# Graph attention kernel: tile numbers packed four to a register word, destination rows broadcast by DMA instead of by TensorE

## The edit

Tile numbers (below 64) are packed four to a 24-bit word when the kernel starts; TensorE and VectorE load words, eight for a half of 31 visits, and unpack each number with a shift and a mask in registers. The destination rows are stored once to HBM as bf16 rows; for each half of a superblock the SP queue loads them broadcast over the 128 partitions (31 x 128 bf16 on each), and the transposed one-hot is made from that tile in SBUF instead of from a PSUM bank. The spreading matmuls and the cast that fed them go.

```diff
+PACK = 4
+NWORD = -(-HG // PACK)
+TBITS = 6
...
+            rdall = sb("rdall", [P, 2, HG * P], BF16)
...
+            def tile_of(eng, words, u):
+                word = eng.snap(words[u // PACK], min_val=0, max_val=(1 << TBITS * PACK) - 1)
+                low = word >> (TBITS * (u % PACK)) if u % PACK else word
+                return nc.s_assert_within(low & ((1 << TBITS) - 1), 0, NT - 1,
+                                          skip_runtime_bounds_check_because="a word holds numbers of tiles")
...
+                    def load_rd(order, m_sb, q, used):
+                        if used is not None:
+                            sp.wait_ge(s["hot_t_made"], used)
+                            sp.wait_ge(s["rd_spread"], 16 * order)
+                        sp.dma_start(rdall[:, q, :],
+                                     rdrows[bass.ds(m_sb * G + q * HG, HG), :].rearrange("v e -> (v e)")
+                                     .partition_broadcast(P)).then_inc(s["rd_spread"], 16)
...
-                    tiles = [pe.alloc_register(f"tile{k}") for k in range(HG)]
+                    words = [pe.alloc_register(f"word{k}") for k in range(NWORD)]
...
-                    def spread(B, bi, q, hn):
-                        b0, n = BATCH[bi]
-
-                        pe.wait_ge(s["hot_t_made"], B if bi >= 2 else B - bi + 1)
-                        for k in range(n):
-                            last = t.matmul(banks[bi % 2][:, k * P:(k + 1) * P],
-                                            identb[:, bass.ds(q * HG + b0 + k, 1)].broadcast_to([P, P]),
-                                            rdb[:, hn, :], start=True, stop=True)
-                        last.then_inc(s["spread"], 1)
-
                     def pick(B, bi, taken=None):
                         b0, n = BATCH[bi]
+                        tiles = [pe.snap(tile_of(pe, words, b0 + k)) for k in range(n)]
                         pe.wait_ge(s["hot_t_made"], B + 2)
...
-                            tile = pe.snap(tiles[b0 + k], min_val=0, max_val=NT - 1)
...
-                            t.load(tiles, ntile[0:1, bass.ds(nxt + q * HG, HG)])
                             for bi, (b0, n) in enumerate(BATCH):
...
-                                spread(B, bi, q, 1 - h)
...
+                                if bi == 0:
+                                    t.load(words, ntile[0:1, bass.ds(nxt + q * NWORD, NWORD)])
...
-                    VR = 4 * (-(-HG // 8))
-                    tiles = [dve.alloc_register(f"vtile{k}") for k in range(VR)]
+                    VR = NWORD // 2
+                    words = [dve.alloc_register(f"vword{k}") for k in range(NWORD)]
...
-                        dve.wait_ge(s["spread"], B + 1)
-
+                        b0, n = BATCH[bi]
+                        if bi == 0:
+                            dve.wait_ge(s["rd_spread"], 16 * (order + 1))
                         dve.wait_ge(s["d_picked"], B if bi >= 2 else B - bi + 1)
-                        v.tensor_scalar(hot_t[:, bi % 2, 0:n * P], banks[bi % 2][:, 0:n * P],
+                        v.tensor_scalar(hot_t[:, bi % 2, 0:n * P], rdall[:, bass.ds(q, 1), b0 * P:(b0 + n) * P],
                                         iota_col[:, :], None, ALU.is_equal).then_inc(s["hot_t_made"], 1)
...
-                                if u % VR == 0:
-                                    some = min(VR, HG - u)
-                                    v.load(tiles[0:some], ntile[0:1, bass.ds(first + q * HG + u, some)])
+                                if u % (VR * PACK) == 0:
+                                    w0 = u // PACK
+                                    v.load(words[w0:w0 + VR], ntile[0:1, bass.ds((2 * pr + h) * 2 * NWORD + q * NWORD + w0, VR)])
+                                tile = dve.snap(tile_of(dve, words, u))
```

More of the change, by code:

```diff
@@ L23 @@
 NV = NSB * G
+PACK = 4
+NWORD = -(-HG // PACK)
+TBITS = 6
+assert NT <= 1 << TBITS and TBITS * PACK <= 24
 BIG = 2.0 ** 100
@@ L74, in build @@
     struct = nc.dram_tensor("struct", (NV, NFIELD * P), FP32).ap()
+    rdrows = nc.dram_tensor("rdrows", (NV, P), BF16).ap()
     tirows = nc.dram_tensor("tirows", (NV, L * P), FP32).ap()
     perv = nc.dram_tensor("perv", (2, NV), FP32).ap()
-    perv_i = nc.dram_tensor("perv_i", (1, NV), INT32).ap()
+    packed = nc.dram_tensor("packed", (1, NSB * 2 * NWORD), INT32).ap()
     ctx = ExitStack()
@@ L104, in build @@
         carry_not = sb("carry_not", [P, NSB])
-        ntile = sb("ntile", [1, NV + G], INT32)
+        ntile = sb("ntile", [1, (NSB + 1) * 2 * NWORD], INT32)
         wx = sb("wx", [P, L, WXW])
@@ L132, in build @@
             pv = sb("pv", [NSB, 3, G])
-            pvi = sb("pvi", [NSB, G], INT32)
+            pvw = sb("pvw", [NSB, 2, NWORD])
+            pvi = sb("pvi", [NSB, 2, NWORD], INT32)
+            rdnar = sb("rdnar", [G, HS, P], BF16)
             rowv = sb("rowv", [G, 3, NSB])
@@ L191, in _ @@
                             sp.dma_start(rows[:, :, f * P:(f + 1) * P], a[n][:, :, :]).then_inc(masks_stored, 16)
+                        sp.dma_start(rdrows[hh * HS * G:(hh + 1) * HS * G, :].rearrange("(s r) f -> r s f", r=G),
+                                     rdnar[:, :, :]).then_inc(masks_stored, 16)
                     sp.wait_ge(row_made, 1)
@@ L194, in _ @@
                         sp.dma_start(perv[f, :].rearrange("(s r) -> s r", r=G), pv[:, f + 1, :]).then_inc(row_stored, 16)
-                    sp.dma_start(perv_i[0, :].rearrange("(s r) -> s r", r=G), pvi[:, :]).then_inc(row_stored, 16)
+                    sp.dma_start(packed[0, :].rearrange("(s w) -> s w", w=2 * NWORD),
+                                 pvi[:, :, :].rearrange("s q w -> s (q w)")).then_inc(row_stored, 16)
                     sp.wait_ge(row_stored, 48)
-                    sp.dma_start(ntile[:, 0:NV], perv_i).then_inc(row_back, 16)
+                    sp.dma_start(ntile[:, 0:NSB * 2 * NWORD], packed).then_inc(row_back, 16)
                     sp.wait_ge(row_back, 16)
-                    sp.wait_ge(masks_stored, 16 * 10)
+                    sp.wait_ge(masks_stored, 16 * 12)
                 @block.gpsimd
@@ L214, in _ @@
                                             base=0, pattern=[[-1, P]], channel_multiplier=1).then_inc(consts_made, 1)
-                    nc.gpsimd.memset(ntile[:, NV:NV + G], 0)
+                    nc.gpsimd.memset(ntile[:, NSB * 2 * NWORD:(NSB + 1) * 2 * NWORD], 0)
                     nc.gpsimd.memset(zeros[:, :], 0.0).then_inc(consts_made, 1)
@@ L256, in _ @@
                         if hh:
-                            dve.wait_ge(masks_stored, 80)
+                            dve.wait_ge(masks_stored, 96)
                             dve.wait_ge(columns_turned, NB)
@@ L267, in _ @@
                         link(v.tensor_scalar(a["rd"][:, :, :], a["tmp"][:, :, :], -1.0, None, ALU.add))
+                        link(v.tensor_copy(rdnar[:, :, :], a["rd"][:, :, :]))
                         for n, off in (("rf", 0), ("rb", 2)):
@@ L305, in _ @@
                     link(v.tensor_copy(pv[:, :, :], banks[5][0:NSB, 0:3 * G].rearrange("p (f g) -> p f g", f=3)))
-                    v.tensor_copy(pvi[:, :], pv[:, 0, :]).then_inc(row_made, 1)
+                    halves = pv[:, 0, :].rearrange("s (q v) -> s q v", q=2)
+                    link(v.tensor_copy(pvw[:, :, :], halves[:, :, 0::PACK]))
+                    for k in range(1, PACK):
+                        some = len(range(k, HG, PACK))
+                        link(v.scalar_tensor_tensor(pvw[:, :, 0:some], halves[:, :, k::PACK], float(1 << TBITS * k),
+                                                    pvw[:, :, 0:some], ALU.mult, ALU.add))
+                    v.tensor_copy(pvi[:, :, :], pvw[:, :, :]).then_inc(row_made, 1)
                     dve.wait_ge(weights_loaded, 16 * (3 * L + 3))
@@ L355, in build @@
             cvs = sb("cvs", [G, 2], INT32)
-            rdb = sb("rdb", [P, 2, P], BF16)
+            rdall = sb("rdall", [P, 2, HG * P], BF16)
             hot_t = sb("hot_t", [P, 2, 4 * P], BF16)
@@ L390, in build @@
             names = ["x_loaded", "nodes_ready", "x_staged", "x_turned", "x_turned_kept", "h_made", "h_kept", "h_ready",
-                     "table_stored", "struct_used", "slots_free", "index_staged", "rd_rows", "spread", "hot_t_made",
+                     "table_stored", "struct_used", "slots_free", "index_staged", "rd_spread", "hot_t_made",
                      "d_picked", "dve_links", "logits_cols", "logits_rows", "prefix_max", "tails_row", "carry_row",
@@ L414, in build @@
             DLAYER = (NSB + 1) * DSB
+            RLAYER = (NSB + 1) * 2
+            def tile_of(eng, words, u):
[3 more added lines that the diff above has]
+                                          skip_runtime_bounds_check_because="a word holds numbers of tiles")
             assert NBT % 2 == 0 and NBT == EPS_ * NGRP // 2
@@ L497, in store_ti, with next_rd @@
```

(63 more changed lines are left out.)

## The program it belongs to

```python
def layer(h_in, p):
    Wl, asl, adl, Wel, ael, bl, gl, bel = p
    h = h_in @ Wl
    a = (h @ asl)[src_f] + (h @ adl)[dst_f] + ea_f @ (Wel @ ael)
    a = jnp.where(a > 0, a, 0.2 * a)
    m = jax.ops.segment_max(a, dst_f, num_segments=n)
    ea = jnp.exp(a - m[dst_f])
    denom = jax.ops.segment_sum(ea, dst_f, num_segments=n)
    alpha = ea / denom[dst_f]
    out = jax.ops.segment_sum(h[src_f] * alpha[:, None], dst_f, num_segments=n) + bl
    ...  # normalised over the features, scaled by gl, shifted by bel
h, _ = jax.lax.scan(layer, x, (W, att_src, ...))
x = _layernorm(x + h)
```

## Where the time went without the edit

| | |
|---|---|
| median of the timed runs | 7210.86 us (7210.02, 7210.86, 7227.2) |
| span of the profiled execution | 7210.9 us |
| busy: TensorE, weight loads, VectorE, ScalarE, GpSimd | 59%, 50%, 54%, 27%, 67% |
| gathers on GpSimd (L588), 4836 | 4575.7 us busy, 946 ns each |
| sums on TensorE (L789), 9672 matmuls | 2369.3 us busy |
| accumulation on VectorE (L1164), 4836 | 1412.8 us busy |
| one-hot on VectorE (L1169), 4836 | 1365.2 us busy |
| spreading on TensorE (L719), 5022 matmuls | 729.6 us busy |
| transposed one-hot on VectorE (L1017), 1296 | 943.2 us busy, 728 ns each |
| DMA moved | 482.89 MB, mean 67 GB/s |

### Profiler output for the unedited kernel

The page is one execution under the profiler, slowest core; times in us unless marked ns, Lnnn a source line. Parts: engine busy times, 40 slices in busy tenths (PEclk is TensorE's granted clock), DMA queues, the critical chain, the costliest instruction groups (busy, mean ns, idle before and its releaser), DMA issues.

```text
span 7210.9 us, 140835 instructions
## 1 busy us (share of the span) xinstructions
PE 4218.4 (59%) x25874; PEld 3578.7 (50%) x25875; DVE 3926.4 (54%) x13919; ACT 1926.2 (27%) x6043; POOL 4809.7 (67%) x5100
## 2 busy tenths in 40 slices
PE   0667777777767644556555555553555655655652
PEld 0666666666666433444444444442444544444441
DVE  4145555555555563555555555554555655655556
ACT  0233333333333312223223223221232232222222
POOL 2476666666666725777777777744777777777762
PEclk9666666666666655666666666665666666666665
DMA  1433333333333202222222222211222222222221
GB/s 53 119 99 99 101 99 101 99 102 99 98 102 100 56 7 54 57 56 58 57 56 58 56 56 58 56 33 34 56 58 56 57 58 56 56 58 56 57 52 36
DMA packets 270914, 482.89 MB, mean 67 GB/s; under 512 B 117877, under 2 KB 158730, under 8 KB 270651
## 3 DMA queue, kind: packets, MB, share of 16 engines
q0 software_dynamic: 163488, 326.43, 19.9%
q1 hardware_dynamic: 105575, 151.78, 7.0%
q10 hardware_dynamic: 1588, 2.40, 0.1%
HBM read 455.77 MB, written 24.41 MB: 67 GB/s over the span
## 4 chain that ended last, share of the span: by engine, by line
POOL 42%; issue 23%; PE 19%; DVE 7%; DVEq 3%; ACT 1%; DMA 1%; ACTq 0%; POOLq 0%; SPq 0%
POOL ring L588 42%; PE bank L789 7%; PE bank L668 5%; PE bank L677 3%; DVEq L1157 2%; DVE hot L1169 2%; PE bank L719 2%; PE bank L700 1%; DVE nodes L1164 1%; PE bank L731 1%; ACT ring L913 1%; DVE nodes L1218 1%; DMA table<-hbuf 0%; DVE nodes L1216 0%; DVE stats L995 0%
## 5 line engine op out<-in xcount | busy, mean ns | idle before, releaser
L588 POOL DMA_INDIRECT ring<-table,ixs x4836 | 4575.7, 946 | 1723.8 <-issue 1521.0
L789 PE MATMUL bank<-ring,hot 128*128 x9672 | 2369.3, 399 | 575.5 <-DVE nodes L1164 321.1
L1164 DVE TENSOR_TENSOR nodes<-nodes,bank 128x134 f32 x4836 | 1412.8, 292 | 2125.1 <-PE bank L789 1629.7
L789 PEld LDWEIGHTS bank<-ring,hot 128*128 128x128 f32 x9672 | 1905.3, 273 | 886.5 <-issue 835.9
L913 ACT ACTIVATE ring<-ring,wcol x4836 | 1456.7, 390 | 137.2 <-DVE ring L1138 132.0
L1169 DVE TENSOR_SCALAR hot<-iota_row,rdcol 128x128 f32<-128x128 f32 x4836 | 1365.2, 303 | 67.8 <-DVE nodes L1149 38.0
L719 PE MATMUL bank<-rdb,identb 128*128 128x128 bf16 x5022 | 729.6, 266 | 1095.6 <-issue 1095.6
L719 PEld LDWEIGHTS bank<-rdb,identb 128*128 x5022 | 492.3, 116 | 1183.3 <-issue 1109.1
L1017 DVE TENSOR_SCALAR hot_t<-bank,iota_col 128x512 bf16<-128x512 f32 (+1 forms) x1296 | 943.2, 728 | 171.7 <-PE bank L719 164.0
L902 ACT ACTIVATE wrow<-diff 62x128 f32<-62x128 f32 x78 | 24.1, 309 | 3421.9 <-DVE diff L1126 3421.9
L731 PEld LDWEIGHTS bank<-dsplit,hot_t 128*128 128x128 bf16 x5022 | 457.2, 111 | 154.0 <-issue 34.0
(11 more groups left out here) (170 smaller groups left out, 1828.6 us busy)
## 6 DMA issues: line engine op xcount, KB each, us to landing
ea<-in_edge_attr SPq DMA_DIRECT2D x197, 512.0 KB
ring<-table,ixs POOLq DMA_INDIRECT x4836
strow<-struct SPq DMA_DIRECT2D x80, 155.0 KB
table<-hbuf SPq DMA_DIRECT2D x3, 3185.0 KB, 18.4
tirow<-tirows SPq DMA_DIRECT2D x54, 93.0 KB
tnat<-tcol SPq DMA_DIRECT2D x195, 12.0 KB
out<-nodes SPq DMA_DIRECT2D x6, 448.0 KB
flags<-perv SPq DMA_DIRECT2D x160, 0.2 KB
```

Source lines behind the costliest of these rows:

```text
L588: p.indirect_dma_start(ring[:, h * G + k, 0:ROW], None, table, bass.IndirectOffsetOnAxis(ixs[:, h, k:k + 1], 0))\
L789: t.matmul(visit_sum(u), hot[:, u % 8, :], ring[:, bass.ds(h * G + q * HG + u, 1), :], start=True, stop=True)\
L1164: v.tensor_tensor(own, own, visit_sum(u), ALU.add)\
```

## On the chip

The edit saved 3.0% of the run time.

The kernel after takes 7001.46 us (median of four runs, 6986.26 to 7021.75) against 7210.44 us before, measured beside it: a ratio of 0.9702, 95% interval 0.9675 to 0.9729.

A forecast was written before the change was run, and what follows sets the result against it. The prediction took layers 1 and 2 as bound by GpSimd's gathers and layer 0 by the slower consumer loop. It summed 7211 - 190 (slot waits) - 40 (layers' ends) to about 6980 us, range 6930 to 7100.

The forecast's parts named there:

- Layers 1 and 2 are bound by the gathers and do not move: Steady part of layers 1 and 2: GpSimd issuing gathers binds, 62 take 77.5 us per superblock; the change touches none of that.
- 15 to 20 us less per superblock: Consumer loop: net shortening expected per superblock, more than the 9.5 us needed for layer 0 to become bound by the gathers.
- The 201.5 us of waiting for slots in layer 0 go: GpSimd's wait for slots that VectorE frees: nearly all of 201.5 us goes; the sum takes off 190 us.
- The layers' ends lose some 40 us: After each layer's last gather GpSimd waits about 90 us; 10 to 18 us per layer goes, some 40 in all.
- The loads shrink by about four, as their registers do: TensorE's 7.8 us load of 31 registers and VectorE's 3.4 us load of 16 shrink by about four.
- The spreading matmuls and their hand-over add to the gain: Consumer loop: sixteen times a superblock, 0.6 us of spreading matmuls goes, with the hand-over to VectorE.
- Unpacking costs about 10 us per superblock: Shifts and masks for each of 62 tiles on two engines: 0.1 to 0.2 us a tile, about 10 us.
- The broadcast does not stretch the gathers: The broadcast, about 2 MB per superblock, runs on a queue with room; gathers last 947 ns beside edge loads, 946 without.
- A little setup comes back: Setup: a little time is added back, with no size given.
- The feared slower time: Broadcast and VectorE's bf16 SBUF reads stretch 4836 gathers by some 70 ns, +340 us, about 7320 us; chance of slower 0.09.

## Looking back

### Why the prediction was right, and where its sum was not

The main cause: in layer 0 the loop that consumes the gathered rows was held up at each half of a superblock by loads of tile numbers into registers that started off a 16-byte boundary. TensorE's load of 31 took 7.3 us there, and 2.6 us on the boundary. The change's packed words always lie on it, and there are only eight of them: 0.59 us. A kernel that did nothing but pad the unpacked numbers to such addresses took 6966.32 us against 7221.31 us, a ratio of 0.9647, and its wait for slots fell from 201.5 us to 0.9 us; the change itself has 0.9702 (0.9675 to 0.9729, against 0.9631 to 0.9663 for the padding), so it gains a little less than padding alone. VectorE's loads became short by the same padding; both engines' loads lie on the chain of work in layer 0 before, and no run tells them apart.

- **Layers 1 and 2 are bound by the gathers and do not move: right.** From 3000 to 4200 us there are 959 gathers after and 960 before, 948 and 946 ns each. VectorE, done sooner, waits for rows instead. Its waits from 3000 to 4400 us, before and after:

```profile
DVE ixs L1028 <- DMA ring<-table,ixs: 21.7, 17, 2.5
```

```profile
DVE ixs L1065 <- DMA ring<-table,ixs: 219.5, 18, 15.1
```

  That is 1.2 us for each of 18 superblocks before and 12.2 us after: a consumer some 11 us faster, worth nothing there. The prediction had 15 to 20 us less per superblock; 11 us is short of that, but more than the 9.5 us that layer 0 needed.
- **The 201.5 us of waiting for slots in layer 0 go: right.** The row is gone, and all idle time of layer 0's gathers from 720 to 2000 us but 0.6 us is issue.
- **The layers' ends lose some 40 us: right in kind, a little too small.** They lost 56.8 us, 18.9 us per layer, a little above the 10 to 18 us forecast.
- **The loads shrink by about four, as their registers do: mis-sized.** TensorE's shrank by twelve (7307 to 591 ns) and VectorE's by ten (3397 to 345 ns), because two things multiply: the address (31 registers in 7307 ns off the boundary, in 2602 ns on it) and the number (31 registers in 2602 ns, 8 in 591 ns, both on the boundary). Per register that is 236, 84 and 74 ns. The Trainium skill, "Runtime: NRT & Kernel Launch", section "Instruction fetch mechanics", gives a load of registers about 200 ns a register even in bulk, where it speaks of loads that the runtime adds. The loads here are the kernel's own, from a table in SBUF: the traces come near that figure off the boundary (236 ns) and lie far below it on the boundary (84 and 74 ns).
- **The spreading matmuls and their hand-over add to the gain: the term that was wrong.** The prediction added 16 times 0.6 us per superblock to what the loads give. With the broadcast as the only change the kernel took 7160.97 us against 7221.31 us, a gain of 60 us where the padding alone gained 255 us; in the execution that was profiled, which at 7193.68 us lies 33 us above the median, 183.3 us of waiting for slots were left. Once the loads were short, the broadcast gave nothing that can be told: padded numbers alone took 6966.32 us and padded numbers with the broadcast 6979.55 us; packing alone has a ratio of 0.9689 (0.9673 to 0.9706) and the whole change 0.9702 (0.9675 to 0.9729). The prediction said nothing of TensorE's clock. In that profiled execution the granted clock in layer 0 was 0.61 instead of 0.69, and TensorE's other matmuls took 93.9 us more where 107.2 us of spreading had gone. That the clock is the reason is not shown by a run of its own.
- **Unpacking costs about 10 us per superblock: about right.** Accumulations of VectorE that follow one another start 0.59 us apart after and 0.45 us before; 0.14 x 62 = 8.7 us.
- **The broadcast does not stretch the gathers: right.** They take 948 ns instead of 946, 9.7 us in all, with DMA at 93 instead of 67 GB/s. The feared slower time, 7320 us from 70 ns more per gather, did not come about.
- **A little setup comes back: right.** The wait for the input is 13.2 us longer. The two kernels that padded or packed the numbers without the broadcast had 123.5 and 124.4 us, the two that had the broadcast without packing 135.2 and 136.0 us: the delay comes with the broadcast.

So the forecast of 6980 us held because the wait that it removed was the right one and had only 201.5 us to give; a consumer faster than the gathers gains no more. There was luck in the sum: the loads alone were enough for what the prediction put down to loads and spreads together, and since only the wait counts, the error in the terms did not show in the total. The packed half of the change is enough for the whole gain, and padding, a simpler edit, does at least as much.

### What to carry to other kernels

Look at the source-line view of register loads, not only at busy time: a row of 7.8 us of "issue" before a weight load was a load of indices, and a spread of 2.6 to 7.4 us in equal loads pointed to their addresses. Lay such tables out so that each load starts at a multiple of 16 bytes before rewriting anything to make them smaller. When a wait has a fixed total, judge each part of a change by itself: parts that each shorten it do not add. And look at the granted clock after taking out TensorE work: with the broadcast alone it fell here, and the matmuls that were left took longer.

### What was not expected of the hardware

- The time of a register load from SBUF depends on the start address. With starts 31 words apart in the table every fourth is short, so a start at a multiple of 8 bytes that is not one of 16 is still slow: about 2.6 us against 7.3 us for 31 registers. With every start padded to a multiple of 32 words all loads of 31 took 2597 to 2654 ns, and VectorE's loads of 15 or 16 took 1.1 to 1.6 us, where before their median was 3.4 us.
- TensorE's granted clock moved in ways that the number of its matmuls does not explain. In layer 0 (720 to 2000 us) it was 0.69 before, 0.61 with the broadcast alone, 0.62 with padding and the broadcast, 0.69 with the whole change, 0.77 with padding alone and 0.76 with packing alone. From 3000 to 4200 us it was 0.64 before and 0.50 after: the lower level, 1.2 GHz, throughout, where before it rose to 2.4 GHz for part of the time. Packing alone, with every spread in place, had 0.51 there, padding alone 0.64. What decides it was not isolated. In the steady part of layers 1 and 2 it cost no time, since the gathers bind there.
